# A graph layer with a mixture of experts on one core: edge features in four quarters, half of the selection matrices on ScalarE

**Trace summary.** How to read it: one execution, slowest core, us unless ns; L and a number is a source line. 1 busy time by engine, 2 the same in 40 slices (tenths; PEclk the granted TensorE clock), 3 DMA queues, 4 the chain that set the end, 5 groups by cost and what they waited for, 6 DMA issues and landing times.

```text
span 2149.2 us, 57497 instructions
## 1 busy us (share of the span) xinstructions
PE 2025.3 (94%) x22533; PEld 1509.1 (70%) x22533; DVE 1716.5 (80%) x3638; ACT 741.1 (34%) x1078; POOL 1525.0 (71%) x1588
## 2 busy tenths in 40 slices
PE   6577999999999999999999999999999999999998
PEld 5345677777777777677777677677677677677686
DVE  8567887887887977977977977977978978878863
ACT  5111333333333333333332342432433433333332
POOL 1677777777777777777777777777777777777710
PEclk9768999999999999999999999999999999999999
DMA  8745443443444443434434434434434434434410
GB/s 268 247 129 169 124 126 111 130 124 111 129 121 115 128 120 114 130 116 119 127 113 123 126 110 128 124 113 128 125 110 128 125 111 129 125 111 128 120 43 9
DMA packets 124406, 267.92 MB, mean 125 GB/s; under 512 B 35719, under 2 KB 61743, under 8 KB 123919
## 3 DMA queue, kind: packets, MB, share of 16 engines
q0 software_dynamic: 76768, 211.52, 34.0%
q1 hardware_dynamic: 43664, 46.06, 7.0%
q10 hardware_dynamic: 3712, 6.71, 0.9%
HBM read 244.77 MB, written 19.40 MB: 123 GB/s over the span
## 4 chain that ended last, share of the span: by engine, by line
PE 70%; DVE 13%; issue 5%; POOL 5%; ACT 3%; DVEq 0%; POOLq 0%; ACTq 0%; DMA 0%
PE w_ps L940 14%; PE e_ps L560 13%; PE y_ps L653 9%; PE y_ps L651 8%; PE pair L474 6%; POOL xs L771 5%; PE pair L517 4%; PE pair L930 3%; PE pair L518 3%; PE pair L519 3%; DVE mid L644 3%; DVE mid L645 3%; PE pair L486 2%; ACT L798 1%; PE pair L482 1%
## 5 line engine op out<-in xcount | busy, mean ns | idle before, releaser
L771 POOL DMA_INDIRECT xs<-h_table,src_s x1564 | 1515.1, 969 | 527.0 <-issue 520.3
L643 DVE TENSOR_TENSOR mid<-w_ps,xs 128x512 f32<-128x512 f32 x392 | 269.5, 687 | 282.1 <-PE w_ps L940 248.7
L940 PE MATMUL w_ps<-fc_s,hid 64*128 64x256 f32 x3136 | 456.5, 411 | 1.1 <-ACT hid L798 1.1
L560 PE MATMUL e_ps<-w_s,g_s 128*128 128x256 f32 x1568 | 391.0, 392 | 1.4 <-DVE X L634 0.8
L644 DVE TENSOR_TENSOR mid<-w_ps,xs 128x768 f32<-128x768 f32 x392 | 371.0, 947 | 0.0
L645 DVE TENSOR_TENSOR mid<-w_ps,xs 128x768 f32<-128x768 f32 x392 | 371.0, 946 | 0.0
L560 PEld LDWEIGHTS e_ps<-w_s,g_s 128*128 128x128 f32 x1568 | 283.2, 191 | 116.4 <-issue 84.9
L940 PEld LDWEIGHTS w_ps<-fc_s,hid 64*128 64x128 f32 x3136 | 276.5, 190 | 120.5 <-issue 81.0
L653 PE MATMUL y_ps<-mid,sel 128*32 128x128 f32 x9408 | 334.0, 276 | 0.0
L653 PEld LDWEIGHTS y_ps<-mid,sel 128*32 128x32 f32 x9408 | 277.1, 112 | 69.8 <-issue 3.6
L651 PE MATMUL y_ps<-mid,sel 128*32 128x256 f32 x3136 | 254.0, 396 | 72.3 <-DVE mid L645 60.6
(11 more groups left out here) (121 smaller groups left out, 1702.2 us busy)
## 6 DMA issues: line engine op xcount, KB each, us to landing
xs<-h_table,src_s POOLq DMA_INDIRECT x1564
xnT<-xnT_d SPq DMA_DIRECT2D x25, 256.0 KB
e_s<-in_e SPq DMA_DIRECT2D x196, 32.0 KB
h_table<-hrow SPq DMA_DIRECT2D x24, 256.0 KB, 3.0
xnT_d<-X_all ACTq DMA_DIRECT2D x4, 1536.0 KB, 14.7
X<-in_x SPq DMA_DIRECT2D x24, 256.0 KB, 3.1
out<-X SPq DMA_DIRECT2D x24, 256.0 KB
X_all<-in_x POOLq DMA_DIRECT2D x6, 896.0 KB, 12.1
```

Source lines behind the costliest of these rows:

```text
L560: last = pe.matmul(e_ps[:, t, :], g_s[e % 2][:, m, t * P:(t + 1) * P], w2_s[:, e, m, :], start=(m == 0), stop=(m == 1))
L643: dve.tensor_tensor(mk[:, :, 0:8:7, :], wk[:, :, 0:2, :], x_rows[:, :, None, 0:MUL].to_broadcast((P, n, 2, MUL)), ALU.mult)
L771: pool.indirect_dma_start(xs[v][:, q, pos, :], None, h_table, bass.IndirectOffsetOnAxis(ap=src_s[half][:, r * GT + q * SUBS + pos:r * GT + ...
L940: last = pe.matmul(w_ps[q % 2][:, par, h, :], hid[v][at, h, q * P:(q + 1) * P], fc1_s[at, :], start=True, stop=True)
```

**Timings so far.**

| | before |
|---|---|
| time, median of 3 (us) | 2152.76 (2149.69 to 2153.24) |
| the profiled execution's own time (us) | 2150.95 |
| its span (us) | 2149.2 |
| PE busy (us, share) | 2025.3 (94%) |
| PE weight loads | 1509.1 (70%) |
| DVE busy | 1716.5 (80%) |
| ACT busy | 741.1 (34%) |
| POOL busy | 1525.0 (71%) |
| mean granted TensorE clock | 0.979 |
| chain that ended last | PE 70%, DVE 13%, issue 5%, POOL 5%, ACT 3% |

**Task.**

```python
hid = silu(edge_attr_8 @ fc_w0 / sqrt(NB))              # 200000 x 64
wA, wB, wC, wD = split(hid @ fc_w1 / sqrt(RN))          # 200000 x 256
xs0, xs1 = h0[src], h1[src]                             # gathered node rows, 256 floats an edge
midA = wA * xs0 * sh0
midD = wD * einsum('euc,ec->eu', xs1, sh1) * INV_SQRT3
midB = (wB * xs0)[:, :, None] * sh1[:, None, :]
midC = wC[:, :, None] * xs1 * sh0[:, None, :]
y = segment_sum(concat(mid...), dst)                    # 6250 x 512
x = x + linear(y) + self_connection(layernorm(x))
for e in range(8):                                      # experts, top 2 by softmax of a router
    h = gelu(tokens @ w1[e] + b1[e]); out += combine[:, e:e+1] * (h @ w2[e] + b2[e])
```

**Modification.**

- The hidden layer of a group is computed from four pieces of 256 edge columns instead of two of 512. The features and weights lie in four bands of partitions, 32 apart, and the results go to `pair` (half of it) and to the first half of each bank of `w_ps[1]`. So `first_layer` also waits for the messages that read `w_ps[1]` last, silu is two instructions, and the second quarter's edge weights wait for silu.
- In PE's order `first_layer` now stands ahead of the last `sum_up` of the group before; in ACT's order silu stands ahead of `take_part`.
- The selection matrices of quarters 1 and 3 are made by ACT: 16 `Copy` activations of 128x32 a quarter, each with one column of `sh_s` as its scale. They stand behind `take_part` and behind the second gelu. VectorE keeps quarters 0 and 2.
- On VectorE `norm` (every fourth group) moves behind the messages of quarter 1.

```diff
@@ -117,7 +117,7 @@
         router_s = sb("router_s", [P, 2, NE])
         b1_s = sb("b1_s", [P, NE, 2])
         b2_s = sb("b2_s", [NE, D])
-        fc0_s = sb("fc0_s", [48, P])
+        fc0_s = sb("fc0_s", [96 + 2 * NB, P])
         fc1_s = sb("fc1_s", [P, D])
         riota = sb("riota", [P, RANKS])
         jota = sb("jota", [P, JCOLS])
@@ -128,7 +128,7 @@
         src_s = [sb(f"src_s{k}", [P, BLK * GT], I32) for k in range(2)]
         sh_s = [sb(f"sh_s{k}", [P, BLK * GT, 4]) for k in range(2)]
         zrow = sb("zrow", [P, CW])
-        e8_s = [sb(f"e8_s{v}", [48, WIN]) for v in range(2)]
+        e8_s = [sb(f"e8_s{v}", [96 + 2 * NB, CW]) for v in range(2)]
 
         src_in = [semw(f"src_in{k}") for k in range(2)]
         sh_in = [semw(f"sh_in{k}") for k in range(2)]
@@ -148,8 +148,9 @@
             sp.dma_start(zrow[:, :], z[:, bass.ds(c * CW, CW)].to_broadcast((P, CW))).then_inc(zrow_in, 16)
 
         def load_e8(sp, g, v):
-            for h in range(2):
-                sp.dma_start(e8_s[v][32 * h:32 * h + 2 * NB, :], e8[bass.ds(g, 1), h, :, :].rearrange("g f e -> (g f) e")).then_inc(e8_in[v], 16)
+            for k in range(4):
+                half, h = k // 2, k % 2
+                sp.dma_start(e8_s[v][32 * k:32 * k + 2 * NB, :], e8[bass.ds(g, 1), h, :, half * CW:(half + 1) * CW].rearrange("g f e -> (g f) e")).then_inc(e8_in[v], 16)
 
 
 
@@ -221,8 +222,8 @@
                             sp.dma_start(b1_s[:, :, :], b1).then_inc(wl_in, 16)
                             sp.dma_start(b2_s[:, :], b2).then_inc(wl_in, 16)
                         if p == 4:
-                            for h in range(2):
-                                sp.dma_start(fc0_s[32 * h:32 * h + 2 * NB, :], fc0).then_inc(wl_in, 16)
+                            for k in range(4):
+                                sp.dma_start(fc0_s[32 * k:32 * k + 2 * NB, :], fc0).then_inc(wl_in, 16)
                             for h in range(2):
                                 sp.dma_start(fc1_s[h * RN:(h + 1) * RN, :], fc1).then_inc(wl_in, 16)
                         if p == PAIRS // 3:
@@ -295,7 +296,7 @@
                         if p > 0:
                             h_of(p - 1)
                     h_of(PAIRS - 1)
-                    act.wait_ge(wl_in, 16 * 11)
+                    act.wait_ge(wl_in, 16 * 13)
                     act.mul(wsc_s[:, :, :], wsc_s[:, :, :], float(INV_M * C_S))
                     act.mul(wl2[0:MUL, 0, :], wl2[0:MUL, 0, :], OUT_SCALE)
                     act.mul(wl2[MUL:P, 0, :], wl2[MUL:P, 0, :], OUT_SCALE * INV_SQRT3)
@@ -430,8 +431,8 @@
 
             pool_went_on, dve_went_on, g_went_on = sem("pool_went_on"), sem("dve_went_on"), sem("g_went_on")
             xs_in = [[sem(f"xs_in{v}{q}") for q in range(QS)] for v in range(2)]
-            hid_mm, silu_done, w_mm, eq_done, sel_done, mid_done, y_mm, part_done = (
-                sem("hid_mm"), sem("silu_done"), sem("w_mm"), sem("eq_done"), sem("sel_done"), sem("mid_done"), sem("y_mm"), sem("part_done"))
+            hid_mm, silu_done, w_mm, eq_done, sel_done, sel_odd, mid_done, y_mm, part_done = (
+                sem("hid_mm"), sem("silu_done"), sem("w_mm"), sem("eq_done"), sem("sel_done"), sem("sel_odd"), sem("mid_done"), sem("y_mm"), sem("part_done"))
             S_done, yT_mm, yT_taken, o_mm, o_taken = sem("S_done"), sem("yT_mm"), sem("yT_taken"), sem("o_mm"), sem("o_taken")
             X_in = [sem(f"X_in{k}") for k in range(2)]
             X_last_in, xnT_in = sem("X_last_in"), sem("xnT_in")
@@ -464,6 +465,10 @@
                 if isinstance(c, int):
                     return [d for d in REACH if 0 <= BLK * c + d < NG]
                 return list(REACH)
+
+            def hidden_ps(half):
+
+                return w_ps[1][:, :, 0, :] if half else pair[:, :, 0:CW]
 
 
             def yT_mms(pe, c, k, half, sources):
@@ -702,7 +707,7 @@
                                 if exists(b - 1):
                                     load_chunk(b - 1, 1 - half, i if half else i - 1)
                                 if not isinstance(b, int) or 1 <= b < NBLK - 1:
-                                    sp.wait_ge(mid_done, 16 * b)
+                                    sp.wait_ge(y_mm, 16 * b)
                                     load_src(sp, b + 1, 1 - half)
                                     load_sh(sp, b + 1, 1 - half)
                             if r == 1 and exists(b - 1):
@@ -795,7 +800,20 @@
                         def silu(g, v):
                             act.wait_ge(hid_mm, g + 1)
                             since(act, w_mm, 4 * g - 4)
-                            act.activation(hid[v][:, :, :], pair[:, :, :], ACT.Silu, scale=HID_SCALE).then_inc(silu_done, 1)
+                            for half in range(2):
+                                last = act.activation(hid[v][:, :, half * CW:(half + 1) * CW], hidden_ps(half), ACT.Silu, scale=HID_SCALE)
+                            last.then_inc(silu_done, 1)
+
+                        def select_odd(g, v, half, r, i, q):
+                            if q == 1:
+                                act.wait_ge(eq_done, g + 1)
+                                if r == 0:
+                                    act.wait_ge(sh_in[half], 16 * i + 16)
+                            since(act, y_mm, 4 * g + q - 7)
+                            for t in range(q * SUBS, (q + 1) * SUBS):
+                                for c in range(4):
+                                    last = act.activation(sel[v][:, t, c, :], eq[:, t, :], ACT.Copy, scale=sh_s[half][:, r * GT + t, c:c + 1])
+                            last.then_inc(sel_odd, 1)
 
                         def take_part(g, slot, b, r):
                             act.wait_ge(y_mm, 4 * g + 4)
@@ -843,12 +861,13 @@
                             g, b, r, half = 8 * i + s, 2 * i + s // 4, s % 4, s // 4
                             cm, _, es = experts(i, s)
                             more = not isinstance(g, int) or g + 1 < NG
+                            if more:
+                                silu(g + 1, (s + 1) % 2)
                             if not isinstance(g, int) or g > 0:
                                 take_part(g - 1, (s - 1) % 8, b if r > 0 else b - 1, (r - 1) % 4)
+                            select_odd(g, s % 2, half, r, i, 1)
                             if r == 2 and exists(b - 1):
                                 deviation(b - 1)
-                            if more:
-                                silu(g + 1, (s + 1) % 2)
                             if r == 3 and exists(b - 1):
                                 power(b - 1)
                             if exists(cm):
@@ -864,6 +883,7 @@
                                 gelu(cm, es[1])
                             if r == 2 and exists(b - 1):
                                 upper(b - 1, 1 - half)
+                            select_odd(g, s % 2, half, r, i, 3)
                             if isinstance(g, int) and 0 <= g - W_FROM < NE // 2:
                                 round_w1(act, 2 * (g - W_FROM))
                                 round_w1(act, 2 * (g - W_FROM) + 1)
@@ -924,10 +944,11 @@
                     bad = pe.value_load(flag[0:1, 0:1], min_val=0, max_val=1)
                     with pe.If(bad == 0):
                         def first_layer(g, v, k):
-                            pe.wait_ge(e8_in[v], 32 * k + 32)
-                            for h in range(2):
-                                at = slice(32 * h, 32 * h + 2 * NB)
-                                last = pe.matmul(pair[:, h, :], fc0_s[at, :], e8_s[v][at, :], start=True, stop=True)
+                            pe.wait_ge(e8_in[v], 64 * k + 64)
+                            since(pe, mid_done, 4 * g - 4)
+                            for n in range(4):
+                                at = slice(32 * n, 32 * n + 2 * NB)
+                                last = pe.matmul(hidden_ps(n // 2)[:, n % 2, :], fc0_s[at, :], e8_s[v][at, :], start=True, stop=True)
                             last.then_inc(hid_mm, 1)
 
                         def second_layer(g, v, q):
@@ -942,6 +963,8 @@
 
                         def sum_up(g, v, q):
                             pe.wait_ge(mid_done, 4 * g + q + 1)
+                            if q % 2:
+                                pe.wait_ge(sel_odd, 2 * g + (q + 1) // 2)
                             if q == 0:
                                 since(pe, part_done, g)
                             for c in range(4):
@@ -1002,8 +1025,6 @@
                             kA, cA = 1 - half, b - 1
 
                             second_layer(g, v, 0)
-                            if not isinstance(g, int) or g > 0:
-                                sum_up(g - 1, 1 - v, QS - 1)
                             if more:
                                 if r == 1 and exists(b - 2):
                                     pe.wait_ge(bias_added, b - 1)
@@ -1014,14 +1035,16 @@
                                 if exists(b - 2):
```

(13 more changed lines are left out.)

**After the run.** Slower: a run takes 2.6% more time than it did.

The changed kernel takes 2206.75 us (median of 5, 2205.48 to 2210.06) against 2152.76 us: 54 us more, a ratio of 1.0257 with a 95% interval of 1.0246 to 1.0269. The forecast was 2135 us; slower had been given 0.35, and the time lies outside the stated range of 2100 to 2200 us. The span of the profiled execution is 2204.6 us, its mean granted TensorE clock 0.971.

A forecast was written before the change was run, and what follows sets the result against it. PE and POOL were taken as both full, POOL at its two buffers' limit. Hidden layer -45, new PE waits +40 and shorter VectorE waits -15 gave -20 us: 2135 us, range 2100 to 2200 us.

The forecast's parts named there:

- the gain of some 45 us from the shorter hidden layer: PE's hidden-layer products as four bands side by side: 40 to 50 us of PE time less.
- the 40 us for PE's waits: New PE waits for ACT's work, worst in layernorm groups: 0.3 to 0.5 us a group, 30 to 50 us in all.
- what an activation costs: ACT's 32 small activations a group, from a 0.217 us row: about 3.3 us a quarter, 6.5 to 7 us a group.
- The sum took these 40 to 50 us off the time: The hidden layer's saved PE time, 0.4 to 0.5 us each, entered the forecast as -45 us.
- PE's waits for ACT: Selections between silu and first gelu delay PE's next expert: 0.3 to 0.5 us a group, 30 to 50 us.
- The sum's +40 us: Entry in the forecast total for new PE waits, put at 30 to 50 us.
- the first 16: ACT's first 16 selection activations of a group stand between silu and first gelu; about 3.3 us.
- that POOL stood two groups ahead: POOL's gathers at the limit of two buffers, about 40 us ahead of messages; shrinking this allows some 30 us.
- the gathers' pace: POOL issues gathers at 1.27 us each, 20.4 us a group of 16; faster PE cannot raise this much.
- the "-45" us of the sum: Entry in the forecast total for PE's shorter hidden layer, estimated at 40 to 50 us of PE time.
- The "-15" us, for VectorE's selections: VectorE loses four selection instructions a group, 164 us mostly off the path; shorter waits for it give some 15 us.
- The rival: ACT's selections delay gelu over 1 us in every group, PE lacks slack: about 2205 us; slower overall given 0.35.

**Why the prediction was wrong.**

**The main cause.** Making the selection matrices on ACT costs 56 us, by the length of the blocks of small activations. With everything else of the change kept and all selections on VectorE the kernel took 2150.6 us, the time before; with two quarters of them on ACT it took 2206.75 us; with each block of 16 activations replaced by one copy of 128x512 at the same place, 2137.7 us. The blocks are in the way at two places: ahead of the first gelu of every group, for which PE's next expert product waits (54.2 us of weight loads waiting, 70 times, against 9.0 us, 25 times, with the selections on VectorE), and ahead of silu in each group with a layernorm, where ACT first waits for VectorE's split of the tile, and then PE's sum (39.1 us) and VectorE's comparison (65.2 us) wait for ACT, 23 times each. Two terms of the prediction's sum failed by this: the gain of some 45 us from the shorter hidden layer, which brought no time, and the 40 us for PE's waits, which were too few.

**Right, with some luck: what an activation costs.** From a row of 0.217 us for 128x16 the prediction put a quarter at about 3.3 us (16 times the row is 3.47 us); it took 3.5 us, 0.218 us for each of 16. The row was the length of one activation of half the width. One of 128x32 is 315 ns long, and only because they overlap back to back, with some 213 ns from start to start (3.51 us less 0.315 us for the last, over 15), does a block come out near the estimate. The Trainium skill has a formula for this ("ScalarE: Activation LUTs", What ACT_TABLE_LOAD costs): 280 ns and 0.833 ns a column with one pointer operand, and some 93 ns of overlap back to back. By it 128x32 takes an estimated 307 ns alone and 214 ns in a row; this trace agrees, with 315 and 213 ns.

**Right in itself, but not worth its time: the hidden layer.** Four bands side by side were to save 0.4 to 0.5 us of PE a group; the block fell from 1.13 to 0.70 us, 42 us in all. The sum took these 40 to 50 us off the time, and that failed: with the bands and all selections on VectorE the kernel took 2150.6 us, as before.

**Right in the mechanism, too small in size: PE's waits for ACT.** The prediction named the block between silu and gelu and put the new waits at 0.3 to 0.5 us a group, 30 to 50 us. Against the same kernel with short blocks they cost 69 us, 0.70 us a group. Against the kernel with all selections on VectorE and a quarter of its gathers left out (2093.6 us) it is 113 us, 1.15 us a group. The sum's +40 us was thus too small. Two things were missing from it:

- The second block. The prediction spoke of "the first 16" only. With quarter 3 alone on ACT the kernel took 2168.3 us, 18 us more than with neither; with quarter 1 alone 2166.8 us, 16 us more. In a group with the layernorm ACT idles 4.71 us ahead of the second block, and the block then holds PE, VectorE and its own silu. That idle time could be read in the profile before, from 600 to 1800 us, where ACT's conversion of the tile waited 70.7 us for VectorE in 15 such groups, 4.7 us each:

```profile
ACT t_hi L555 <- DVE tn L550: 70.7, 15, 4.7
```

- TensorE's clock. The mean over the span was 0.971 against 0.979: (1 - 0.971) x 2204.6 = 64 us of full-speed work lost against 45 us before and 52 us in the same kernel with all selections on VectorE (0.976), so an estimated 12 to 19 us. PE's busy time says about the same: of the 57 us between the spans of these last two, PE is busy 20 us longer for the same products and idle 37 us longer.

**Wrong: that POOL stood two groups ahead.** The prediction took a POOL that "hardly ever waits" for one at the limit of its two buffers, 40 us ahead, and counted on shrinking that lead. Counting shows otherwise. In the kernel before, 737 gathers had been issued at 1000 us, 184 quarters' worth, and the messages of 182 quarters made; at 2000 us it was 1522 gathers (380.5 quarters' worth) and 377:

```profile
0.00:1000.00 1000.00, 712.86 (x737) 0.96 0.47 139
0.00:2000.00 2000.00, 1473.74 (x1522) 0.98 0.44 130
```

```profile
0.00:1000.00 1000.00, 172.23 (x182) 0.96 0.47 139
0.00:2000.00 2000.00, 356.77 (x377) 0.98 0.44 130
```

(The number behind the x is the count, of gathers above, of a quarter's last message instruction below.) The lead was 2 to 3.5 of the 8 quarters that the buffers hold. From the last gather to the last message it was 17.7 us, and 10.6 us with all of the change but the selections on ACT: 7 us were to be had and not 30. In the changed kernel the lead grew from 2 quarters at 200 us to 6 at 1000 us and 7 at 1400 us, and from about 1000 us on POOL was held up too (61.5 us). So the 54 us later end of the messages is made of a first gather 7 us later, a row of gathers 31 us longer (2021 instead of 1990 us) and 16 us more of messages behind it.

**Right, and underrated: the gathers' pace.** 1564 gathers at 1.27 us are 1990 us, and the savings on PE did not shorten them. The change without its selections on ACT brought nothing (2150.6 us, ratio 0.9997), and the same kernel with 12 gathers a group in place of 16 took 2093.6 us: up to 57 us of PE's and VectorE's time lay idle behind the gathers. So the "-45" us of the sum, for the hidden layer, was off the path. The "-15" us, for VectorE's selections, came close in size by luck: with the short blocks on ACT in place of VectorE's selections the kernel was 13 us faster (2137.7 us), but the prediction gave shorter waits for VectorE as the reason, and what got shorter was the row of gathers, by 12 us. The slack also swallowed most of the cost of each block alone, so that 16 and 18 us became 56 us with both. With quarter 1 alone on ACT the row of gathers was 1990 us long, as before, and only the last messages came later, 30.2 us behind the last gather instead of 10.6 us.

**The rival.** The strongest way to the other side was a delay of gelu by "over 1 us in every group", 98 us less the 45 us of the hidden layer, about 2205 us; 2206.75 us was measured. That the number was met so closely is luck, as the mechanism was met in part only: it is one of two blocks, and gelu held PE's weight loads up by 0.77 us (54.2 us over 70 times), not by over 1 us in each of 98 groups.

**What stays open.** The first gather stood at 62.8 and 62.3 us in the two kernels with two bands and at 65.3 to 70.1 us in those with four. The additional loads are the likely cause; they weren't tried alone, and each number is of one profile. How much of the 56 us is clock was worked out from means and busy times, and not isolated. The 57 us of slack take the kernel with 12 gathers a group for the pace of PE and VectorE alone; that fewer gathers also eased these engines wasn't ruled out.

**What to carry to other kernels.**

An engine that is busy a third of the time isn't free: look for the points of its order at which others wait for it, and for how long a block put ahead of them is. Sixteen activations of 32 columns cost 3.5 us where one copy of 512 (without the scaling) costs 0.63 us, so move work over in large pieces, not in front of what the fullest engine waits for, and not behind a long wait of the receiving engine. Before a saving is credited, count what a row of fixed-pace instructions (here gathers) has issued against what has been used: that tells whether its pace or its buffer binds, and how much slack lies under it.

**What the runs showed of the hardware.**

- In the kernel before plus the selections on ACT, each of the 23 waits for ACT's quarter 3 (20 of them 2.36 us long) was followed by some 7 to 10 us at a granted clock of 0.50, and the mean over the span was 0.945. The Trainium skill ("TensorE: Matmul & The Clock Gate", HAM oscillation) describes a loop whose waits throttle the clock in every round; the trace of this kernel agrees. In the changed kernel, where the same wait is 1.72 us in most rounds, only about half of the rounds show a fall, of about 3 us; behind the one at 1059.85 us the clock stayed at 1.00. What decides between the two wasn't separated.
- With one copy a quarter on ACT instead of two selections on VectorE the row of 1564 gathers was 12 us shorter, and POOL was busy 1504 instead of 1516 us. Most gathers took 0.95 us and a few up to 1.4 us. That VectorE's selections stretch them fits these numbers, though not in proportion: with one of the two quarters left on VectorE POOL's gathers were busy 1514 us. Which instructions stretch them wasn't tried.
